# Lane one-hots by Square and Relu on ScalarE in a graph and expert kernel

**Trace summary.** One profiled execution on the slowest core, in us unless ns is written; L12 is line 12 of the kernel. 1 busy time (PEld: TensorE's weight loads), 2 busy tenths in 40 slices (PEclk: granted clock), 3 DMA queues, 4 the chain that ended last, 5 costly groups with the idle time before them and its releaser, 6 DMA issues.

```text
span 1991.9 us, 40501 instructions
## 1 busy us (share of the span) xinstructions
PE 1782.5 (89%) x11167; PEld 1503.9 (76%) x11167; DVE 1022.5 (51%) x2281; ACT 841.0 (42%) x2470; POOL 1227.4 (62%) x1141
## 2 busy tenths in 40 slices
PE   6887998799878888878877888999999999999997
PEld 4655875587655666656665778999999999999997
DVE  6868987998567777644444786411111111111111
ACT  5922851277211465401110566644444444444443
POOL 1167777787777777777777753455444444545443
PEclk9989999999999899999999998999999999999999
DMA  9233333333333333344444667734334343342421
GB/s 316 91 93 99 92 97 96 96 88 86 98 98 102 94 91 92 96 118 132 130 130 120 194 212 262 233 77 124 74 86 124 59 103 85 76 123 37 122 36 20
DMA packets 113105, 224.25 MB, mean 113 GB/s; under 512 B 27286, under 2 KB 76604, under 8 KB 107094
## 3 DMA queue, kind: packets, MB, share of 16 engines
q0 software_dynamic: 61152, 129.45, 26.4%
q1 hardware_dynamic: 32576, 74.98, 11.0%
q10 hardware_dynamic: 19254, 18.32, 2.9%
HBM read 371.77 MB, written 34.91 MB: 204 GB/s over the span
## 4 chain that ended last, share of the span: by engine, by line
PE 48%; POOL 31%; issue 11%; DMA 5%; DVE 3%; SPq 1%; ACT 1%; DVEq 0%; POOLq 0%; ACTq 0%
POOL arena L621 31%; PE bank L1268 18%; PE bank L1284 18%; PE bank L1233 5%; DMA arena<-ytab,arena 3%; PE bank L1008 2%; PE bank L1054 1%; PE bank L1256 1%; SPq L436 1%; DMA gw<-in_gw2t 1%; PE bank L1208 1%; DMA ytab<-arena 1%; DVE agg L1887 0%; DMA agg<-in_b 0%; DMA agg<-xtab_a,arena 0%
## 5 line engine op out<-in xcount | busy, mean ns | idle before, releaser
L621 POOL DMA_INDIRECT arena<-ytab,arena x784 | 834.2, 1064 | 241.4 <-issue 231.1
L1233 PE MATMUL bank<-arena 128*128 x2356 | 641.6, 400 | 128.0 <-SPq L496 125.8
L1233 PEld LDWEIGHTS bank<-arena 128*128 128x128 f32 x2356 | 421.1, 199 | 230.8 <-issue 168.5
L901 ACT ACTIVATE arena<-bank,agg 128x128 f32<-128x128 f32 x840 | 308.9, 368 | 402.0 <-PE bank L1268 344.8
L1268 PEld LDWEIGHTS bank<-arena,agg 128*128 128x128 f32 x3360 | 393.0, 193 | 5.7 <-issue 0.7
L1268 PE MATMUL bank<-arena,agg 128*128 128x128 f32 x3360 | 394.7, 276 | 0.4 <-issue 0.4
L1887 DVE TENSOR_TENSOR agg<-agg,bank 128x257 f32 x589 | 247.9, 421 | 262.6 <-PE bank L1233 231.2
L1284 PE MATMUL bank<-agg,arena 128*128 128x256 f32 x1680 | 380.2, 379 | 0.7 <-DMA agg<-in_b 0.7
L654 POOL DMA_INDIRECT out<-arena x105 | 171.0, 1629 | 323.3 <-issue 239.1
L1284 PEld LDWEIGHTS bank<-agg,arena 128*128 128x128 f32 x1680 | 311.0, 190 | 39.2 <-DMA agg<-in_b 1.2
L761 ACT ACTIVATE arena<-arena 128x1024 f32<-128x1024 f16 x104 | 109.9, 1056 | 360.2 <-DVE arena L1598 353.3
(11 more groups left out here) (269 smaller groups left out, 1614.2 us busy)
## 6 DMA issues: line engine op xcount, KB each, us to landing
agg<-in_w SPq DMA_DIRECT2D x210, 1024.0 KB
agg<-in_b SPq DMA_DIRECT2D x105, 128.0 KB
arena<-ytab,arena POOLq DMA_INDIRECT x784, 2.8
ytab<-arena SPq DMA_DIRECT2D x12, 512.0 KB, 3.2
arena<-in_xt ACTq DMA_DIRECT2D x24, 256.0 KB, 2.8
node<-in_x SPq DMA_DIRECT2D x6, 896.0 KB, 12.3
agg<-in_xt SPq DMA_DIRECT2D x6, 896.0 KB, 12.9
out<-node ACTq DMA_DIRECT2D x6, 896.0 KB
```

The costliest lines, as they stand in the source:

```text
L621: pool.indirect_dma_start(out=rows[:, v % RU, h, 0:D], out_offset=None, in_=ytab[:, :], in_offset=bass.IndirectOffsetOnAxis(ap=rowidx[g % ...
L901: act.activation(hT[:, m, :], hidden_bank(j, m)[:, 0:T], ACT.Relu, bias=b1b[:, b, m:m + 1]).then_inc(s_fr, 1)
L1233: mm = pe.matmul(bank[bank_of(n)][:, 0:W], onehot[n // QUAD % 2][:, n % QUAD, h, :], pair[:, h * W:(h + 1) * W], start=(h == 0), stop=(h = ...
```

**Starting point.**

- median of 3 runs: 2000.46 us
- profiled execution: 1993.64 us, span 1991.9 us
- TensorE matmul busy: 1782.5 us (89%)
- VectorE busy: 1022.5 us (51%)
- ScalarE busy: 841.0 us (42%)
- GpSimd busy: 1227.4 us (62%)
- granted TensorE clock, mean: 0.97

**Task.**

```python
def _L0_gnn_ref(x, W1, b1, W2, b2, edge_index):      # x: 6250 x 256, 100000 edges
    dst, nbr = edge_index
    agg = segment_sum(x[nbr], dst, num_segments=n)
    cnt = segment_sum(ones, dst, num_segments=n)
    return x @ W1.T + b1 + (agg / maximum(cnt, 1)[:, None]) @ W2.T + b2
def _L0_ffn_ref(x, Wg, bg, W1, b1, W2, b2):          # 8 experts, hidden 1024, top 2
    gate_scores = x @ Wg.T + bg
    topk_scores, topk_idx = top_k(gate_scores, 2)
    # softmax of the two, then the weighted sum over experts of
    #   relu(x @ W1[e].T + b1[e]) @ W2[e].T + b2[e]
x = x + _L0_gnn_ref(layernorm(x), ..., stack([src, dst]))
x = x + _L0_ffn_ref(layernorm(x), ...)
```

**Modification.** 102 of the 148 quads are made on ScalarE alone: for each of the 8 one-hots Square(lane - m) over the 128 lane numbers m, in 16 bit, and then one Relu(1 - that) over all 8, which widens to 32 bit. VectorE's `lane_onehots` is called for the other 46: those beside the placing of the second and third group (quads 12 to 25 and 42 to 59), which ScalarE widens as before, and the last 14 (134 to 147), which VectorE writes in 32 bit. The stretch in which the fourth group is placed (quads of the third) is by ScalarE too. `lanes_of` keeps the lanes once in 32 bit for ScalarE's bias, and doubled in 16 bit, in the same memory of the table, only where VectorE makes one-hots of them.

```diff
-DIRECT = SEG0[3] // QUAD
+DIRECT = (SEG0[NG - 1] + FIRST - 2) // QUAD
+def lanes_by_act(q):
+    if q >= DIRECT:
+        return False
+    n = max(q - 1, 0) * QUAD
+    g = max(g for g in range(NG) if SEG0[g] <= n)
+    k = n - SEG0[g]
+    return g >= NG - 2 or not PLACE[g][0] - QUAD < k < PLACE[g][1] + QUAD
...
-        lane2 = [take16(SMAX * HALVES * 2).rearrange("p (k h r) -> p k h r", h=HALVES, r=2) for _ in range(2)]
+        lane_flat = [take(SMAX * HALVES) for _ in range(2)]
+        lane = [a.rearrange("p (k h) -> p k h", h=HALVES) for a in lane_flat]
+        lane2 = [a.bitcast(F16).rearrange("p (k h r) -> p k h r", h=HALVES, r=2) for a in lane_flat]
...
+            def lanes_made(q):
+                g = max(g for g in G if SEG0[g] <= q * QUAD)
+                k = q * QUAD - SEG0[g]
+                act.wait_ge(s_tab, g + 1)
+                if q >= 2:
+                    act.wait_ge(s_oh, q - 1)
+                for i in range(QUAD):
+                    for h in range(HALVES):
+                        act.activation(onehot16[q % 2][:, i * HALVES + h, :], lanes16[:, :], ACT.Square, scale=-1.0, bias=lane[g % 2][:, k + i, h:h + 1]).then_inc(s_apart, 1)
+                act.wait_ge(s_apart, QUAD * HALVES * (lanes_by_act_before(q) + 1))
+                if q >= 2:
+                    act.wait_ge(s_agg, QUAD * (q - 1))
+                act.activation(onehot[q % 2].rearrange("p k h m -> p (k h) m"), onehot16[q % 2], ACT.Relu, scale=-1.0, bias=ones[:, 0:1]).then_inc(s_oh, 1)
...
-            lanes_widened(0)
+            lanes_made(0)
...
                     if k % QUAD == 0 and q < DIRECT:
-                        lanes_widened(q)
+                        if lanes_by_act(q):
+                            lanes_made(q)
+                        else:
+                            lanes_widened(q)
...
-            lane_onehots(0)
...
-                    if k % QUAD == 0 and n // QUAD + 1 < SEG0[NG] // QUAD:
+                    if k % QUAD == 0 and n // QUAD + 1 < SEG0[NG] // QUAD and not lanes_by_act(n // QUAD + 1):
                         lane_onehots(n // QUAD + 1)
```

More of the change, by code:

```diff
@@ L142, with lanes_by_dve, lanes_by_act_before @@
 NOWHERE = 1 << 20
-DIRECT = SEG0[3] // QUAD
+DIRECT = (SEG0[NG - 1] + FIRST - 2) // QUAD
[6 more added lines that the diff above has]
+    return g >= NG - 2 or not PLACE[g][0] - QUAD < k < PLACE[g][1] + QUAD
+def lanes_by_dve(g):
+    at = [k for k in range(SEGS[g]) if not lanes_by_act((SEG0[g] + k) // QUAD)]
+    return slice(at[0], at[-1] + 1) if at else None
+def lanes_by_act_before(q):
+    return sum(lanes_by_act(a) for a in range(q))
 T = 128
@@ L388, in gnn_moe @@
         s_row = [sem(f"rows_in{r}") for r in range(RU)]
-        s_units, s_free, s_oh16, s_oh, s_ohd, s_agg, s_sum = (sem(n) for n in ("units_in", "units_free", "onehot16_ready", "onehot_widened", "onehot_direct", "segment_multiplied", "segment_summed"))
+        s_units, s_free, s_apart, s_oh16, s_oh, s_ohd, s_agg, s_sum = (sem(n) for n in ("units_in", "units_free", "lanes_apart", "onehot16_ready", "onehot_widened", "onehot_direct", "segment_multiplied", "segment_summed"))
         s_w1s, s_w1c, s_mm1, s_add1, s_flat, s_pre = (sem(n) for n in (
@@ L754, in _ @@
                         scaled_column(0, c)
+            def lanes_made(q):
[11 more added lines that the diff above has]
+                act.activation(onehot[q % 2].rearrange("p k h m -> p (k h) m"), onehot16[q % 2], ACT.Relu, scale=-1.0, bias=ones[:, 0:1]).then_inc(s_oh, 1)
             def lanes_widened(q):
-                act.wait_ge(s_oh16, q + 1)
+                act.wait_ge(s_oh16, q + 1 - lanes_by_act_before(q))
                 if q >= 2:
@@ L1500, in lanes_of @@
                 at = [lane_of[:, 0:n, h] for h in range(HALVES)]
+                pairs_at = lanes_by_dve(s)
                 def doubled(a):
-                    return a.rearrange("p (k r) -> p k r", r=1).to_broadcast([P, n, 2])
+                    return a[:, pairs_at].rearrange("p (k r) -> p k r", r=1).to_broadcast([P, pairs_at.stop - pairs_at.start, 2])
                 for h in range(HALVES):
@@ L1510, in lanes_of @@
                 for h in range(HALVES):
-                    begun(v.scalar_tensor_tensor(out=lane2[s % 2][:, 0:n, h, :], in0=doubled(high[:, 0:n]), scalar=part[:, h:h + 1],
-                                                 in1=doubled(at[h]), op0=ALU.is_gt, op1=ALU.mult))
+                    begun(v.scalar_tensor_tensor(out=lane[s % 2][:, 0:n, h], in0=high[:, 0:n], scalar=part[:, h:h + 1],
+                                                 in1=at[h], op0=ALU.is_gt, op1=ALU.mult))
+                if pairs_at is not None:
+                    settle()
+                    for h in range(HALVES):
+                        begun(v.scalar_tensor_tensor(out=lane2[s % 2][:, pairs_at, h, :], in0=doubled(high[:, 0:n]), scalar=part[:, h:h + 1],
+                                                     in1=doubled(at[h]), op0=ALU.is_gt, op1=ALU.mult))
                 settle()
```

**Predicted.** GpSimd's gathers were taken to bound the kernel until about 1120 us. Less stretch of 6, perhaps 4 and 9 us made 19 us at best, 13 were kept, and 1987 us was expected, in 1976 to 2004.

**Outcome.** Change in run time: -1.3%.

| | before | after |
|---|---|---|
| median of 4 runs | 1998.28 us | 1973.64 us (1968.01 to 1976.26) |
| ratio | | 0.9872, 95% interval 0.9853 to 0.9891 |
| profiled execution, span | 1993.64, 1991.9 us | 1968.01, 1965.9 us |
| ScalarE busy | 841.0 us | 1118.8 us |
| VectorE busy | 1022.5 us | 947.6 us |

In a later set the pair took 1996.89 and 1970.08 us, a ratio of 0.9861 (0.9843 to 0.9878). So the change gives 25 to 27 us; 13 were forecast, and 1987 us was to lie in 1976 to 2004 us.

The account below looks back on a forecast made before the run.

Parts of the forecast that it names:

- the bound: Whole kernel until about 1120 us: GpSimd's 784 back-to-back gathers, each followed by a 0.30 us gap, set the time.
- the mechanism: Gathers: VectorE one-hots of L1598 lengthen those they fall into, from 0.95 to 1.4 us or more; 89 us of stretch.
- the deduction: Gain cut from 19 us at best to 13, for gaps elsewhere and the stretch behind 1120 us.
- 19 us at best: Gathers: summed gain of 6 us outside placing, perhaps 4 beside the fourth group's placing and 9 from the 32-bit form.
- the prices "at most": Gather stretch per VectorE one-hot: at most 0.12 us for the 16-bit form and 0.33 us for the 32-bit form.
- the 51 one-hots of 16 bit outside placing: Gathers outside placing: taking these one-hots off VectorE gives 6 us.
- the 30 of the fourth group: Gathers in the fourth group: taking these 32-bit one-hots off VectorE gives 9 us.
- Beside the placing of the fourth group: Gathers there: moving 21 16-bit one-hots gives perhaps 4 us, as other 16-bit work would stretch many anyway.
- ScalarE's room: ScalarE, 660 to 820 us: 3.7 us a quad, 21 quads add 78 us, some 95% full, slack thin.
- The feared loss of 20 to 25 us: Fourth group's placing: ScalarE falls behind, TensorE waits, row buffers fill; 2010 us. Slower by over 0.3% had 0.13.

Follow-up runs that it names:

- the second trace: Another profile of the unaltered changed kernel, from the later set, in which it took 1970.08 us, 0.9861 of before.
- The parts of the change: Changed kernel with the fourth group's 30 quads back on VectorE: 1985.23 us, 0.9958; with the other 71 back instead: 1981.97 us, 0.9937.

**Why the prediction was right in kind and wrong in size.**

**The cause.** GpSimd's 784 gathers run back to back from 108 us to about 1160 us, and their time is the kernel's time up to there. A gather takes 0.945 us, unless it starts while VectorE runs an instruction with both inputs in SBUF; then it is lengthened by what is left of that instruction, less 0.125 us. Moving 102 lane one-hots to ScalarE shortened the gathers' busy time from 834.2 to 811.7 us, and the last one ended 23.3 us sooner. With VectorE made to run those one-hots beside ScalarE's, for nobody, the kernel took 1993.08 us against 1995.56 of before: the gain was gone. With a one-input reduction of about the same length in their place it took 1973.55 us: the gain was there.

Below, a quad is a set of four segments of edges whose 8 lane one-hots are made together, placing is the sorting work that runs beside the sums of the group before, and stretch is what gathers take beyond 0.945 us each.

**Right: the bound and the mechanism.** The prediction said that the gathers bound the kernel until about 1120 us and that one-hots of VectorE stretch the gathers they meet. Both held, the first even longer. It went too far in saying that the long gathers are those that a lane one-hot falls into: of 256 lengthened ones before, 74 began under a lane one-hot, with 25.6 of 93.3 us; most others began under the two-input instructions of counting and placing, which the change leaves.

**Wrong: the deduction.** The sum of the parts was "19 us at best", and 13 were kept, "as gaps elsewhere and the stretch behind 1120 us swallow a part". This is the step that failed most. No row showed such a loss and none came: the idle time before gathers went from 241.4 to 240.2 us, and what follows the last gather took 807.2 us in place of 809.8. Behind the 720th gather the stretch did rise by 1 us (2 us in the second trace), and that is in the sum below. Here the gathers had hardly any idle time but a constant gap of 0.30 us, and all that they were relieved of reached the end. Of the 13 us between the forecast gain of 13 and the 26 of the two traces, the deduction is 6, the prices of the next paragraph 3.4, the gathers' start and gaps 0.9, and the part behind the last gather 2.6; why that part got shorter stays open.

**Wrong: the prices "at most".** They came from one window for each form. For the 51 one-hots of 16 bit outside placing 0.12 us each gave 6 us; in the gathers up to the placing of the fourth group the stretch fell by 10.2 us. For the 30 of the fourth group 0.33 us each is 9.9 us, of which 9 were written down; the two traces differ by 10.8 us in its first 187 gathers and by 9.8 in all, and with those 30 one-hots alone given back, the first 187 rose by 13.7 us. Beside the placing of the fourth group 4 us were forecast and 2.4 found. Together the stretch fell by 22.4 us against the forecast 19. The prices were no upper bounds because the windows were read too low: a short gather was put at 0.95 us and takes 0.945, and the count of a window includes gathers that its edges cut. The 62 gathers that start in 580 to 660 us have 2.8 us of stretch, not 1.25, beside 11 one-hots, and the 151 that start in 860 to 1060 us have 11.1 us, not 8.6, beside 27: 0.26 and 0.41 us each. One window is a short sample as well: in 280 to 340 us 44 gathers have 5.4 us beside 10 one-hots.

**Right: ScalarE's room.** A quad was put at 3.7 us and takes 3.61 where nothing is waited for (8 Squares in 2.43 us, 0.03 us, a Relu of 1.15 us); ScalarE was forecast 95% full in the placing of the fourth group and was 88% busy (141 of 160 us). The feared loss of 20 to 25 us, by which TensorE waits for one-hots and the row buffers fill, did not come. It does exist: with 8 more Squares a quad ScalarE was busy for 79.7 of 80 us, GpSimd waited 22.0 us for row buffers in 760 to 860 us, and the kernel took 1986.33 us. That is 13 to 17 us above the changed kernel; the first 59 gathers there lost nothing. And with the last 14 quads moved too, the kernel took 1976.27 us (0.9915 of before, against 0.9872 and 0.9861): the gathers ended 4 us sooner, but ScalarE, with normalization to do there, was busy for 93 of 100 us and the last segment was summed 6.6 us later.

**Not settled.** The parts of the change gain 1.05 points in sum and the whole 1.28 to 1.39; their intervals overlap, so an interplay was not shown. What the moved 21 quads beside the fourth placing bring is between nothing and 7 us. Nor was it tried whether a gather's 0.30 us gap could be shortened.

**What to carry to other kernels.**

Where GpSimd issues indirect DMAs back to back and bounds a stage, the price of a VectorE instruction is how long it still runs when a gather starts, if both of its inputs are in SBUF; with one input in PSUM, or as a reduction of one input, it cost nothing here. If gathers start at random, the price grows with the square of the instruction's length, so cutting it into pieces may do more than moving it. Here the kernel before with its long two-input instructions in pieces and nothing moved took 1963.95 us, less than the changed kernel's 1970.08, and both together took 1947.74 us. Sum such costs over all gathers, not from one window, and don't deduct what no row shows.

**What was not expected of the hardware.**

- The lengthening is exact. A 1.22 us one-hot that started at 880.22 us held the gather of 880.93 to 0.81 us past its own end. In the trace of before all 268 gathers that began at least 0.04 us into a TENSOR_TENSOR with both inputs in SBUF fit the rule within 0.016 us: 86.1 us measured, 85.9 by the rule.
- It goes by the moment of the gather's start. A gather already running when the one-hot starts keeps its 0.95 us, and so did the 15 gathers before and 9 after that began less than 0.04 us behind such an instruction. VectorE's one-hots beside gathers keep their duration (1.215 to 1.294 us, median 1.220, for the 32-bit form before).
- A TENSOR_REDUCE (0.81 or 1.35 us) over a gather's start and sums with one input in PSUM cost the gather nothing (66 gathers, 0.1 us in all; 124 gathers, 0.4 us). A few instructions with a single tensor input, in SBUF, did: under a CAST two gathers of before were lengthened by 0.12 and 0.20 us.
- Pieces back to back let a gather in between mostly, but not always: of 20 gathers that began under a piece of 344 elements, six waited through later pieces too and carry 6.3 us of the 7.3, where the rule gives 1.8 for all.
